# Attention block on one core: one 128-row split of q and k per half on each engine, with DMA moving the parts

## The chip, the cores and the metric

The kernel runs on one core of one Trainium2 chip. The metric is the device time of the launch in microseconds (us); less is better. Engines are named as in the profile: PE is TensorE (its weight loads are PEld), DVE is VectorE, ACT is ScalarE, POOL is GpSimd, SP is SyncE, which here only issues DMAs.

## The reference

For each of 16 images, x has 512 channels by 1024 tokens. What is computed, cut to what matters:

```python
qkv = (xt @ W_qkv + b_qkv).reshape(B, N, 8, 192)        # xt: 16 x 1024 x 512
q, k, v = jnp.split(qkv, 3, axis=-1)                    # 64 wide each
attn = softmax(jnp.einsum('bihd,bjhd->bhij', q, k) * 64 ** -0.5)
res = einsum('bhij,bjhd->bihd', attn, v).reshape(B, N, 512) @ W_out + b_out + xt
y = relu6(w_guide @ mean_over_tokens(res))              # 128 wide, per image
y = relu6(batch_norm(w_fuse @ y))                       # 512 wide, per image
out = res + y                                           # y added to every token
```

All of it is float32. The kernel holds each matmul operand as a high part and a low part (the value minus its rounded high part) and adds the products, so each of q and k has two parts too.

## The kernel before

**Stages.** An image has 8 heads; a head h has 16 units u (two halves of 512 queries, 8 key blocks of 128 each). In a unit PE makes the scores of one key block (two matmuls, L1075 and L1076, into one of two banks `ps_s`), then the two products with v of the unit three before (`values`, L1089 with `p_hi`, L1094 with `p_lo`), then one matmul for the row maxima of the next head (`row_max`, L1047, into the single bank `ps_m`), and then pieces of other work that `beside(h, u)` lists: the projections `qk` of coming heads, the transposes `shift`, the denominators `den`, the output projection `out`. ACT takes two exponentials per unit (`p_hi` L645, `p_raw` L659), POOL makes `p_lo` from them (L484), DVE sums the exponentials (L872) and reduces the row maxima (L817). Between images stands a seam (`SEAM`), in which PE makes v of the next image and row maxima of its head 0. Where the text below numbers images, heads and units, it counts from 0.

**What sets the order.** All orders are written out by hand: each engine walks the same units, takes what is due in each, and waits on semaphores. Nothing overtakes on an engine, SP's DMA issues included.

**q and k.** `qk` projects 128 rows at once into a bank of `ps_p`: q in rows 0 to 63, k in rows 64 to 127. For half 0 of a coming head this ends in u=15, for half 1 in u=5. ACT then writes the high parts with two operations of 64 rows: k into the lower half of `k_twice` (L584) and q into the upper half of `q_both` (L586). DVE writes the low parts, also with two: q's into the lower half of `q_both` (L796, one or two units later) and k's into `k_low` (L803, another unit later). SP copies k's high part to the upper half of `k_twice` (`twice`, L354). `row_max` multiplies `q_both` (128 rows) by `k_twice`; `scores` adds `k_low` times `q_shift`.

**The reciprocal's round trip.** At u=15 SP, after `twice`, writes the reciprocal of the half-0 denominators to DRAM (L384), waits for that write, and reads it back spread over 64 rows (L388). POOL's `normalise` (L499) waits for that read. It stands in POOL's order at u=3 of the next head, behind that unit's `p_lo`. In heads 2, 4 and 6 ACT has `split_res` (L635) at u=4, which waits for the same `normalise`; POOL then makes `res_lo` (L506).

**Head 3.** At u=1 to 4 SP issues four loads of 512 KB into `acc` (L315). Behind them in its order is the row of maxima for half 1 (`shift_operand`, L370), which `scores` needs at u=8.

**x.** The next image's x comes in eight chunks: five through the single buffer `x_raw`, in heads 6 and 7, split by ACT (L555) and DVE (L751), and three in the seam through `p_raw`, split by ACT and POOL. `guide_t` and `fuse_t`, the gate's weights, stay in SBUF all the time.

Of the kernel before, what the change touches and what calls it, by code (L numbers as in the profile page):

```python
# [5 lines left out]
P = 128  # L6
# [53 lines left out]
X_LOAD_AT = {6: (6, 12), 7: (1, 6, 11)}  # L60
X_AT = {6: (10, 15), 7: (4, 9, 14)}
# [5 lines left out]

SET_UP_AT = {(0, 7): "guide", (0, 8): "fuse", (0, 9): "b_res"}
# [64 lines left out]
def attention_block_kernel(nc, x, w_qkv, b_qkv, w_out, b_out, w_guide, w_fuse, gamma, beta, mean, var, out):  # L133
# [4 lines left out]
    with ExitStack() as ctx:  # L138
# [14 lines left out]
        x_raw = sb("x_raw", [P, HALF])  # L153
# [4 lines left out]
        k_low = sb("k_low", [P, 2, TOK], F32R)  # L158
        q_shift = sb("q_shift", [P, 2, HALF], F32R)
# [17 lines left out]
        guide_t = sb("guide_t", [P, CK, RED])  # L177
        fuse_t = sb("fuse_t", [P, C])
# [10 lines left out]
        y2 = sb("y2", [P, 4, CK])  # L189
        rcp_dram = nc.dram_tensor("rcp_dram", [2, HALF], F32, kind="Internal").ap()  # L190
# [23 lines left out]
        x_loaded = sem("x_loaded")  # L214
# [17 lines left out]
        k_hi_done = sem("k_hi_done")  # L232
# [30 lines left out]
        k_in = [sem("k_in0"), sem("k_in1")]  # L263
        shift_in = [sem("shift_in0"), sem("shift_in1")]
# [26 lines left out]
        n_x_dma = last(X_BESIDE, 16)  # L291
        n_shift_dma = last(HEADS, 32)
        n_head_dma = last(HEADS, 16)
# [8 lines left out]
        guide_raw, fuse_raw = res[:, 0, :], res[:, 1, :]  # L302
        top_row = q_shift[P - 32:P - 28, :, 0:P]
# [8 lines left out]
        def _(sp):  # L312
# [76 lines left out]

            def store(b, m):  # L390
                sp.wait_ge(y_done, b * CK + m + 1)
                sp.dma_start(out_v[b][:, m, :], acc[:, m, :]).then_inc(stored[m], 16)

            def attention(b, first, end, prev):
                for g in range(first, end):
# [5 lines left out]
                    for item in beside(h, u):  # L401
                        if item[0] == "shift":
                            shift_operand(b, item[1], item[2])
                        if whole(item):
                            twice(b, item[1], item[2])
                    for of, half in due(DEN, h, u):
                        spread_den(b, of, half)
                    for of, half in due(RCP, h, u):
                        spread_rcp(b, of, half)
                    if prev and h == 2 and u in STORE_AT:  # L410
# [11 lines left out]
            def seam(b):  # L422
                for item in SEAM:
                    if item[0] == "qk":
                        twice(b + 1, 0, item[1])
# [8 lines left out]
                    if item[0] == "qk early":  # L434
                        twice(b + 1, 1, 0)

            for half in range(2):
                twice(0, 0, half)
            copy_q(0, 0, 0)
            shift_operand(0, 0, 0)  # L440
            twice(0, 1, 0)
# [102 lines left out]
        def _(act):  # L544
# [5 lines left out]
            def split_x(b, j):  # L550
                if j < X_BESIDE:
                    act.wait_ge(x_loaded, n_x_dma(b - 1, j))
                else:
# [694 lines left out]
```

## Time and profile before

| | us |
|---|---|
| median of 3 runs | 4657.88 (4656.56 to 4662.64) |
| the profiled execution, its time | 4653.48 |
| its span, first to last instruction | 4651.7 |
| PE busy | 4265.5 (92%) |
| DVE busy | 3803.1 (82%) |
| ACT busy | 3306.2 (71%) |
| POOL busy | 3174.1 (68%) |

The granted TensorE clock is 0.989 of full over the span. The busy shares are means over stages with different limits, and PE's matmuls are pipelined, so that its busy share holds stalls too. Of the chain that ended last, PE has 49%, waits that the profile names no cause for 19%, DVE 15%, ACT 9% and POOL 7%. The DMA engines are busy for a sixth of the span.

### The profile page before, as it was taken

Reading aid. Unit: us, or ns where it says so; the run is one execution under the profiler, and the core shown is the slowest. Engines: PE = TensorE matmul, PEld = TensorE weight load, DVE = VectorE, ACT = ScalarE, POOL = GpSimd, SP = SyncE. Lnnn points to the kernel's source line nnn. Section 1 sums busy time; section 2 is a strip of 40 time slices with the busy share of each in tenths; the row PEclk is TensorE's granted clock in tenths of the full one; section 3 lists DMA queues with packets and bytes.
Section 4 is the critical chain, followed back from the end, with each engine's and each line's share of the span. In section 5 each row is a group of like instructions: output and inputs, shape, how many; then the busy total and the mean of one; then the engine's idle time right before and its main releaser. Section 6 shows DMA issues by size and latency. Waiting matters only on the chain.

```text
span 4651.7 us, 78632 instructions
## 1 busy us (share of the span) xinstructions
PE 4265.5 (92%) x17448; PEld 3157.7 (68%) x17448; DVE 3803.1 (82%) x6368; ACT 3306.2 (71%) x6089; POOL 3174.1 (68%) x2489
## 2 busy tenths in 40 slices
PE   7999999999999999999999999999999999999997
PEld 5666666666766667666666666666666666666665
DVE  6878878788787887878878788787887878888786
ACT  5767767677676776767767677676776767767676
POOL 3867757677576775767757677676775767767676
PEclk9999999999999999999999999999999999999999
DMA  2111112121121211212112121111211112111121
GB/s 73 44 41 59 33 32 63 39 60 33 32 62 40 60 34 30 62 40 62 33 30 63 36 62 40 31 56 38 63 41 40 48 35 62 41 40 48 35 61 37
DMA packets 180045, 213.70 MB, mean 46 GB/s; under 512 B 95408, under 2 KB 96944, under 8 KB 179504
## 3 DMA queue, kind: packets, MB, share of 16 engines
q1 hardware_dynamic: 162224, 176.27, 14.1%
q10 hardware_dynamic: 17280, 31.46, 2.2%
q8 instruction: 187, 3.06, 0.3%
q14 instruction: 354, 2.90, 0.3%
HBM read 105.40 MB, written 34.08 MB: 30 GB/s over the span
## 4 chain that ended last, share of the span: by engine, by line
PE 49%; issue 19%; DVE 15%; ACT 9%; POOL 7%; ACTq 1%; DVEq 0%; DMA 0%; POOLq 0%; SPq 0%
PE ps_p L1015 10%; PE ps_m L1047 6%; PE ps_p L998 6%; PE ps_s L1075 6%; PE ps_s L1076 6%; PE ps_o L1089 5%; PE ps_o L1094 5%; DVE top_half L817 4%; DVE ps_t L872 4%; POOL p_lo L484 3%; PE ps_s L1033 3%; ACT p_raw L659 2%; DVE k_low L803 2%; POOL res L499 2%; DVE q_both L796 1%
## 5 line engine op out<-in xcount | busy, mean ns | idle before, releaser
L484 POOL TENSOR_TENSOR p_lo<-p_raw,p_hi 128x512 fp32r<-128x512 f32 x1792 | 2313.9, 1299 | 1104.0 <-ACT p_raw L659 1025.6
L817 DVE TENSOR_REDUCE top_half<-ps_m 128x1 f32<-128x512 f32 x2048 | 1404.5, 686 | 294.5 <-PE ps_m L1047 282.6
L645 ACT ACTIVATE p_hi<-ps_s 128x512 fp32r<-128x512 f32 x2048 | 1219.5, 595 | 589.0 <-PE ps_s L1076 543.8
L872 DVE TENSOR_TENSOR ps_t<-ps_t,p_raw 128x512 f32<-128x512 f32 x1536 | 1062.9, 692 | 135.8 <-ACT p_raw L659 126.0
L659 ACT ACTIVATE p_raw<-ps_s 128x512 f32<-128x512 f32 x1792 | 1065.7, 595 | 0.0
L1047 PE MATMUL ps_m<-k_twice,q_both 128*128 128x512 f32 x2048 | 877.6, 429 | 169.2 <-DVE top_half L817 139.1
L1075 PE MATMUL ps_s<-q_both,k_twice 128*128 128x512 f32 x2048 | 827.6, 404 | 55.9 <-issue 28.9
L1089 PE MATMUL ps_o<-p_hi,vv 128*128 128x512 f32 x2048 | 817.6, 399 | 0.0
L1094 PE MATMUL ps_o<-p_lo,vv 128*128 128x512 f32 x2048 | 814.3, 398 | 2.3 <-POOL p_lo L484 2.2
L1076 PE MATMUL ps_s<-q_shift,k_low 65*128 65x512 f32 x2048 | 815.1, 398 | 0.0
L1047 PEld LDWEIGHTS ps_m<-k_twice,q_both 128*128 128x128 f32 x2048 | 387.2, 189 | 503.0 <-DVE top_half L817 369.1
L1075 PEld LDWEIGHTS ps_s<-q_both,k_twice 128*128 128x128 f32 x2048 | 388.0, 189 | 196.9 <-ACT ps_t L659 60.1
L499 POOL TENSOR_TENSOR res<-res,side 64x512 f32<-64x512 f32 x256 | 329.2, 1286 | 200.8 <-DMA side<-rcp_dram 182.4
L1094 PEld LDWEIGHTS ps_o<-p_lo,vv 128*128 128x128 f32 x2048 | 392.3, 192 | 97.5 <-POOL p_lo L484 8.8
L1089 PEld LDWEIGHTS ps_o<-p_hi,vv 128*128 128x128 f32 x2048 | 392.0, 191 | 88.5
L1015 PE MATMUL ps_p<-x_hi,wqkv_hi 128*128 128x512 f32 x1024 | 409.1, 400 | 44.1 <-DVE wqkv_lo L760 24.3
L1076 PEld LDWEIGHTS ps_s<-q_shift,k_low 65*128 65x128 f32 x2048 | 388.2, 190 | 79.9
L1015 PE MATMUL ps_p<-x_lo,wqkv_hi 128*128 128x512 f32 x1024 | 421.7, 412 | 0.0
L1015 PE MATMUL ps_p<-x_hi,wqkv_lo 128*128 128x512 f32 x1024 | 404.5, 395 | 0.0
L490 POOL TENSOR_TENSOR sum_lo<-p_sum,sum_hi 128x512 fp32r<-128x512 f32 x256 | 337.2, 1317 | 66.7 <-ACT sum_hi L608 66.7
L796 DVE SCALAR_TENSOR_TENSOR q_both<-ps_p,b_qk,q_both 64x512 fp32r<-64x512 f32 x256 | 190.6, 745 | 149.7 <-ACT q_both L586 143.9
L998 PE MATMUL ps_p<-res_hi,wout_hi 128*128 128x512 f32 x506 | 216.3, 427 | 82.2 <-ACT side L629 48.0
(105 smaller groups left out, 5664.5 us busy)
## 6 DMA issues: line engine op xcount, KB each, us to landing
acc<-in_x_dram SPq DMA_DIRECT2D x66, 512.0 KB, 5.8
k_twice<-k_twice SPq DMA_DIRECT2D x256, 128.0 KB, 2.2
q_shift<-q_both SPq DMA_DIRECT2D x256, 128.0 KB
side<-rcp_dram SPq DMA_DIRECT2D x256, 128.0 KB, 3.2
out_dram<-acc SPq DMA_DIRECT2D x64, 512.0 KB, 3.5
x_raw<-in_x_dram ACTq DMA_DIRECT2D x75, 256.0 KB, 2.9
p_raw<-in_x_dram ACTq DMA_DIRECT2D x45, 256.0 KB, 4.2
q_shift<-q_shift SPq DMA_DIRECT2D x256, 2.0 KB
```

The source lines that it names most:

```text
L484: nc.gpsimd.tensor_tensor(out=p_lo[:, g % LO_BUFS, :], in0=p_raw[:, g % RAW_BUFS, :], in1=p_hi[:, g % HI_BUFS, :].bitcast(F32), op=ALU.sub ...
L645: nc.scalar.activation(p_hi[:, g % HI_BUFS, :], ps_s[:, g % SCORE_BANKS, :], ACT.Exp, scale=SCALE).then_inc(p_hi_done, 1)
L659: nc.scalar.activation(raw, ps_s[:, g % SCORE_BANKS, :], ACT.Exp, scale=SCALE).then_inc(p_raw_done, 1)
L817: nc.vector.tensor_reduce(out=top_half[:, 4 * half + block, kh:kh + 1], in_=ps_m[:, :], op=ALU.max, axis=AX_X).then_inc(max_done, 1)
L872: nc.vector.tensor_tensor(out=p_sum[:, :] if kt == KT - 1 else ps_t[:, :], in0=ps_t[:, :], in1=p_raw[:, g % RAW_BUFS, :], op=ALU.add).then ...
L998: done = mm(to, a, c, start=(i == 0), stop=(i == n - 1))
L1015: done = mm(ps_p[:, half, :], *terms[i], start=(i == 0), stop=(i == len(terms) - 1))
L1047: mm(ps_m[:, :], q_both[:, h % 2, first:first + P], k_twice[:, h % 2, half_cols[kh]], start=True, stop=True).then_inc(max_ps, 1)
L1075: mm(to, k_twice[:, h % 2, keys], q_both[:, h % 2, half_cols[half]], start=True, stop=False)
L1076: mm(to, k_low[0:DK + 1, h % 2, keys], q_shift[0:DK + 1, half, :], start=False, stop=True).then_inc(score_ps, 1)
L1089: mm(to, vv[:, kt, h, :], p_hi[:, g % HI_BUFS, :], start=(kt == 0), stop=False)
L1094: mm(to, vv[:, kt, h, :], p_lo[:, g % LO_BUFS, :], start=False, stop=(kt == KT - 1)).then_inc(pv_ps, 1)
```

## The change

ACT now makes both high parts in one operation of 128 rows, into `q_both` (q's in rows 0 to 63, k's for the time being in rows 64 to 127). SP copies k's high part from there to both halves of `k_twice` (`spread_high`, two DMAs). DVE makes both low parts in one operation of 128 rows, into a new tile `qk_low`, in the unit where q's low part was made. SP then copies k's low part to `k_low` and, once the copies of the high part have landed, q's low part to the lower half of `q_both` (`spread_low`, two DMAs that end `low_out`). `row_max` waits for `low_out` where it waited for DVE. Before the next use of `qk_low` DVE waits for `low_out` too.

`x_raw` gives its place to `qk_low`. The gate's two weight tiles become one, `gate_w`, of two halves; x's five chunks pass through these two halves in turn, at other units than before, and the weights are kept in DRAM (`gate_dram`) and loaded back in each image at the start of head 0.

```diff
-X_LOAD_AT = {6: (6, 12), 7: (1, 6, 11)}
-X_AT = {6: (10, 15), 7: (4, 9, 14)}
+X_LOAD_AT = {6: (4, 8, 13), 7: (2, 5)}
+X_AT = {6: (10, 15), 7: (3, 8, 14)}
...
-            def twice(b, h, half):
-
-                sp.wait_ge(k_hi_done, n_qk(b, 2 * h + half))
+            def spread_high(b, h, half):
+
+                sp.wait_ge(qk_hi_done, n_qk(b, 2 * h + half))
                 cols = (h % 2, half_cols[half])
-                sp.dma_start(k_twice[(slice(0, DK), *cols)].bitcast(F32),
-                             k_twice[(slice(DK, P), *cols)].bitcast(F32)).then_inc(k_in[half], 16)
+                for to in (slice(0, DK), slice(DK, P)):
+                    sp.dma_start(k_twice[(to, *cols)].bitcast(F32),
+                                 q_both[(slice(DK, P), *cols)].bitcast(F32)).then_inc(k_in[half], 16)
+
+            def spread_low(b, h, half):
+
+                i = 2 * h + half
+                cols = (h % 2, half_cols[half])
+                sp.wait_ge(qk_lo_done, n_qk(b, i))
+                sp.dma_start(k_low[(slice(0, DK), *cols)].bitcast(F32),
+                             qk_low[DK:P, :].bitcast(F32)).then_inc(low_out, 16)
+                sp.wait_ge(k_in[half], n_k_dma(b, h))
+                sp.dma_start(q_both[(slice(DK, P), *cols)].bitcast(F32),
+                             qk_low[0:DK, :].bitcast(F32)).then_inc(low_out, 16)
...
+            def load_gate_w(b):
+
+                sp.wait_ge(x_lo_dve, n_x_dve(b, X_BESIDE - 1))
+                sp.dma_start(gate_w[:, :, :], gate_dram).then_inc(gate_in, 16)
...
                         if whole(item):
-                            twice(b, item[1], item[2])
+                            spread_high(b, item[1], item[2])
+                            spread_low(b, item[1], item[2])
...
+                    if prev and (h, u) == GATE_W_AT:
+                        load_gate_w(b)
...
                 act.wait_ge(qk_ps, n_qk(b, 2 * h + half))
                 cols = (h % 2, half_cols[half])
-                nc.scalar.activation(k_twice[(slice(DK, P), *cols)], ps_p[DK:P, half, :], ACT.Identity,
-                                     bias=b_qk[DK:P, h:h + 1]).then_inc(k_hi_done, 1)
-                nc.scalar.activation(q_both[(slice(0, DK), *cols)], ps_p[0:DK, half, :], ACT.Identity,
-                                     bias=b_qk[0:DK, h:h + 1]).then_inc(qk_hi_done, 1)
+                nc.scalar.activation(q_both[(slice(None), *cols)], ps_p[:, half, :], ACT.Identity,
+                                     bias=b_qk[:, h:h + 1]).then_inc(qk_hi_done, 1)
...
+            def qk_lower(b, h, half, prev=True):
+
+                i = 2 * h + half
+                dve.wait_ge(qk_hi_done, n_qk(b, i))
+                if prev or i:
+                    dve.wait_ge(low_out, (b * 2 * HEADS + i) * 32)
+                nc.vector.scalar_tensor_tensor(out=qk_low[:, :], in0=ps_p[:, half, :], scalar=b_qk[:, h:h + 1],
+                                               in1=q_both[:, h % 2, half_cols[half]].bitcast(F32),
                                                op0=ALU.add, op1=ALU.subtract).then_inc(qk_lo_done, 1)
...
                 if i in (0, KT):
-                    pe.wait_ge(qk_lo_done, n_qk(b, 2 * h + half))
-                if i in (0, 4):
-                    pe.wait_ge(k_in[kh], n_head_dma(b, h))
+                    pe.wait_ge(low_out, n_low_dma(b, 2 * h + half))
+                if i == 4:
+                    pe.wait_ge(k_in[1], n_k_dma(b, h))
...
+                if u == 4:
+                    pe.wait_ge(low_out, n_low_dma(b, 2 * h + 1))
...
+                pe.wait_ge(gate_in, loads * 16)
                 pe.wait_ge(avg_done, n_one(b, 0))
```

On SP, from u=15 of head 2 to u=1 of head 3, the kernel before has this in a row (semaphores waited for in brackets; `rcp_dram` is the reciprocal's place in DRAM, `side` where it comes back, L364 copies q's high part into `q_shift`):

```order
L354 DMA k_twice<-k_twice 64x512 [waits k_hi_done]
L384 DMA rcp_dram<-rcp_sp 128x4 [waits rcp_done]
L387 REGISTER_ALU
L388 DMA side<-rcp_dram 64x512 [waits rcp_out]
L361 REGISTER_ALU
L364 DMA q_shift<-q_both 64x512 [waits score_ps]
L315 ISA [waits stored0]
L315 DMA acc<-in_x_dram 128x1024
```

On SP at the same place the kernel after has:

```order
L360 DMA k_twice<-q_both 64x512 [waits qk_hi_done]
L360 DMA k_twice<-q_both 64x512
L368 DMA k_low<-qk_low 64x512 [waits qk_lo_done]
L370 REGISTER_ALU
L371 DMA q_both<-qk_low 64x512 [waits k_in0]
L401 DMA rcp_dram<-rcp_sp 128x4 [waits rcp_done]
L404 REGISTER_ALU
L405 DMA side<-rcp_dram 64x512 [waits rcp_out]
L378 REGISTER_ALU
L381 DMA q_shift<-q_both 64x512 [waits score_ps]
L320 ISA [waits stored0]
L320 DMA acc<-in_x_dram 128x1024
```

The reciprocal's write and read, and all that follow, now stand behind two DMAs that wait for DVE and for the copies of the high part.

On DVE, from u=0 to u=2 of a head, the kernel before has (`res` is the join of half 0, L864 the low part of the first exponentials):

```order
L852 TENSOR_TENSOR res<-ps_o,side 64x512
L864 TENSOR_TENSOR p_lo<-ps_t,p_hi 128x512
L817 TENSOR_REDUCE top_half<-ps_m 128x1
L796 SCALAR_TENSOR_TENSOR q_both<-ps_p,b_qk,q_both 64x512
L872 TENSOR_TENSOR ps_t<-ps_t,p_raw 128x512
L817 TENSOR_REDUCE top_half<-ps_m 128x1
L803 SCALAR_TENSOR_TENSOR k_low<-ps_p,b_qk,k_twice 64x512
L872 TENSOR_TENSOR ps_t<-ps_t,p_raw 128x512
```

On DVE at the same place the kernel after has:

```order
L878 TENSOR_TENSOR res<-ps_o,side 64x512
L890 TENSOR_TENSOR p_lo<-ps_t,p_hi 128x512
L843 TENSOR_REDUCE top_half<-ps_m 128x1
L830 SCALAR_TENSOR_TENSOR qk_low<-ps_p,b_qk,q_both 128x512
L898 TENSOR_TENSOR ps_t<-ps_t,p_raw 128x512
L843 TENSOR_REDUCE top_half<-ps_m 128x1
L898 TENSOR_TENSOR ps_t<-ps_t,p_raw 128x512
```

The low parts are made at the place of q's, and the operation one unit later is gone.

On SP, in the seam, from the projection of head 1's half 0 on, the kernel before has (L370 is the row of maxima for head 0, the last of its operands that `scores` waits for):

```order
L388 DMA side<-rcp_dram 64x512 [waits rcp_out]
L352 REGISTER_ALU
L354 DMA k_twice<-k_twice 64x512 [waits k_hi_done]
L370 DMA q_shift<-q_shift 1x4x128 [waits top_row_done]
L364 DMA q_shift<-q_both 64x512 [waits qk_hi_done]
```

On SP at the same place in the seam the kernel after has:

```order
L405 DMA side<-rcp_dram 64x512 [waits rcp_out]
L357 REGISTER_ALU
L360 DMA k_twice<-q_both 64x512 [waits qk_hi_done]
L360 DMA k_twice<-q_both 64x512
L368 DMA k_low<-qk_low 64x512 [waits qk_lo_done]
L370 REGISTER_ALU
L371 DMA q_both<-qk_low 64x512 [waits k_in0]
L387 DMA q_shift<-q_shift 1x4x128 [waits top_row_done]
```

The row of maxima moves behind the four copies and their two waits.

## Rows read from the trace of the kernel before

**Rows 1.** Waits of the whole run: engine, line, releaser, us in total, times, longest.

```profile
PEld ps_m L1047 <- DVE top_half L817: 369.1, 638, 2.5
ACT res_hi L635 <- POOL res L499: 119.2, 87, 7.6
PEld ps_p L1015 <- DVE x_lo L751: 17.3, 15, 1.2
```

**Rows 2.** Groups of instructions: form, count, busy us, mean ns of one, idle before.

```profile
L837 DVE SCALAR_TENSOR_TENSOR acc<-ps_p,acc 128x512 f32<-128x512 f32 x122 | 83.3, 683 | 2.0 <-PE ps_p L998 1.1
```

**Rows 3.** DMA issues of the whole run: count, KB each, median us to landing.

```profile
k_twice<-k_twice SPq DMA_DIRECT2D x256, 128.0 KB, 2.2
side<-rcp_dram SPq DMA_DIRECT2D x256, 128.0 KB, 3.2
```

**Rows 4.** Timeline, image 6, head 6: start, us, engine, line, idle before and its releaser.

```profile
1975.60 0.69 ACT L584 ACTIVATE k_twice<-ps_p,b_qk 64x512 fp32r<-64x512 f32 x1 [0.52 <-PE ps_p L1015]
...
1976.31 0.51 SPq L354 DMA_DIRECT2D k_twice<-k_twice  x1
...
1976.86 0.58 SPq L384 DMA_DIRECT2D rcp_dram<-rcp_sp  x1
...
1979.44 0.46 SPq L388 DMA_DIRECT2D side<-rcp_dram  x1
...
1980.08 0.74 DVE L796 SCALAR_TENSOR_TENSOR q_both<-ps_p,b_qk,q_both 64x512 fp32r<-64x512 f32 x1
...
1984.96 1.28 POOL L499 TENSOR_TENSOR res<-res,side 64x512 f32<-64x512 f32 x1 [0.16 <-POOL p_lo L484]
...
1986.36 0.63 ACT L635 ACTIVATE res_hi<-res 128x512 fp32r<-128x512 f32 x1 [1.59 <-POOL res L499]
...
1991.37 0.49 PE L998 MATMUL ps_p<-res_hi,wout_hi 128*128 128x512 f32 x1 [1.16 <-ACT side L629]
```

**Rows 5.** Timeline, image 6, head 5: the same columns.

```profile
1948.45 0.46 SPq L388 DMA_DIRECT2D side<-rcp_dram  x1
...
1954.46 1.29 POOL L499 TENSOR_TENSOR res<-res,side 64x512 f32<-64x512 f32 x1
...
1955.71 2.54 POOL L484 TENSOR_TENSOR p_lo<-p_raw,p_hi 128x512 fp32r<-128x512 f32 x2
...
1958.96 0.40 PE L1094 MATMUL ps_o<-p_lo,vv 128*128 128x512 f32 x1
...
1959.87 0.50 PE L998 MATMUL ps_p<-res_hi,wout_hi 128*128 128x512 f32 x1 [0.28 <-ACT side L629]
```

**Rows 6.** Timeline of SP's DMA issues, image 6, head 3.

```profile
1884.50 1.99 SPq L315 DMA_DIRECT2D acc<-in_x_dram  x4
1891.04 0.65 SPq L370 DMA_DIRECT2D q_shift<-q_shift  x1
```

**Rows 7.** Stretches in head 3: us, busy of five engines, PEclk, DMA share, GB/s.

```profile
1891.50:1892.50 1.00, 1.00 (x6) 0.80 (x5) 1.00 (x3) 0.97 (x3) 0.86 (x1) 1.00 0.33 133
```

**Rows 8.** Timeline of PE, image 6, head 3: first scores of unit 8.

```profile
1894.71 0.39 PE L1075 MATMUL ps_s<-q_both,k_twice 128*128 128x512 f32 x1
```

**Rows 9.** Timeline of SP's DMA issues, seam between images 6 and 7.

```profile
2038.82 1.78 SPq L354 DMA_DIRECT2D k_twice<-k_twice  x1
...
2067.05 0.46 SPq L354 DMA_DIRECT2D k_twice<-k_twice  x1
2068.05 0.65 SPq L370 DMA_DIRECT2D q_shift<-q_shift  x1
```

**Rows 10.** Timeline of PE, the same seam: row maxima, and the first scores.

```profile
2043.98 0.39 PE L1047 MATMUL ps_m<-k_twice,q_both 128*128 128x512 f32 x1
...
2056.21 0.50 PE L1047 MATMUL ps_m<-k_twice,q_both 128*128 128x512 f32 x1 [0.31 <-DMA k_twice<-k_twice]
...
2070.06 0.50 PE L1047 MATMUL ps_m<-k_twice,q_both 128*128 128x512 f32 x1 [2.03 <-DVE top_half L817]
...
2072.04 0.39 PE L1075 MATMUL ps_s<-q_both,k_twice 128*128 128x512 f32 x1
```

More of the change, by code:

```diff
@@ L212, in attention_block_kernel @@
         set_chain = sem("set_chain")
-        x_loaded = sem("x_loaded")
+        x_loaded = [sem(f"x_loaded{j}") for j in range(X_BESIDE)]
+        gate_kept = sem("gate_kept")
+        gate_in = sem("gate_in")
         x_seam_loaded = [sem(f"x_seam_loaded{j}") for j in range(2 * CK - X_BESIDE)]
@@ L409, in attention @@
                         spread_rcp(b, of, half)
+                    if prev and (h, u) == GATE_W_AT:
+                        load_gate_w(b)
+                    if not prev and (h, u) == GATE_KEPT_AT:
+                        keep_gate_w()
                     if prev and h == 2 and u in STORE_AT:
@@ L424, in seam @@
                     if item[0] == "qk":
-                        twice(b + 1, 0, item[1])
+                        spread_high(b + 1, 0, item[1])
+                        spread_low(b + 1, 0, item[1])
                         if item[1] == 0:
@@ L434, in seam @@
                     if item[0] == "qk early":
-                        twice(b + 1, 1, 0)
+                        spread_high(b + 1, 1, 0)
+                        spread_low(b + 1, 1, 0)
             for half in range(2):
-                twice(0, 0, half)
+                spread_high(0, 0, half)
+                spread_low(0, 0, half)
             copy_q(0, 0, 0)
             shift_operand(0, 0, 0)
-            twice(0, 1, 0)
+            spread_high(0, 1, 0)
+            spread_low(0, 1, 0)
             attention(0, 0, FIRST, False)
@@ L890, in attention @@
                     for half, at in enumerate(QK_LOW):
-                        for part, low in enumerate((q_low, k_lower)):
-                            for item in beside(*divmod(g - at - part, UNITS)) if g >= at + part else []:
-                                if whole(item) and item[2] == half:
-                                    low(b, item[1], half)
+                        for item in beside(*divmod(g - at, UNITS)) if g >= at else []:
+                            if whole(item) and item[2] == half:
+                                qk_lower(b, item[1], half)
                     if has_next and g and (g - 1) % UNITS in X_AT.get((g - 1) // UNITS, ()):
@@ L1123, in shared, with gate1 @@
                     reader[item[4]] = (out_done, n_out(b, out_i(*item[1:4])))
-            def gate1(b):
+            def gate1(b, loads):
+                pe.wait_ge(gate_in, loads * 16)
                 pe.wait_ge(avg_done, n_one(b, 0))
@@ L1140, in tail_item @@
                     free(0)
-                    gate1(b)
+                    gate1(b, loads)
                     reader[0] = (y1_done, n_one(b, 0))
```

59 lines of the change are left out of this document (25 added, 34 removed).

## The prediction

> **What bounds the kernel now.** I read the waits of the whole run first. PE is the engine that is nearly full, so what counts is what holds PE. Its largest wait is the row maxima's: one bank, so the next matmul waits until DVE has reduced the last, 369 us at its weight loads [rows 1]. DVE is late there because it makes other things in between, the low parts of q and k among them. That speaks for the change. The second thing to see is small in the list and decides, I think: ACT waits 119 us, up to 7.6 us at a time, for POOL's `normalise` [rows 1]. So `normalise` already lies on a path that ends late, in the heads where ACT has `split_res`. Then I read one head of each kind by its timeline, because the waits don't say what is next in line.
>
> **What the change takes away.** ACT: one operation of 0.69 us of two [rows 4]. DVE: one operation of two; the 64-row one takes 0.74 [rows 4], and a 128-row one of the same kind 0.683 [rows 2], so the merged one costs 0.68 to 0.74; I take 0.69, the row of 128. Both happen twice per head. In u=0 to 4 PE would gain at most about 1.4 us per head by this (0.69 of ACT ahead of the second score matmul, 0.69 of DVE ahead of the row maxima), if nothing else became late.
>
> **What it adds: SP's order.** SP issues four DMAs per half where it issued one, 0.55 us apart (the distance of the first two issues in rows 4). The issue time itself hides, SP idles. But SP stands still in `spread_low` until DVE has made the low parts, and the reciprocal's write and read stand behind that. Head 6 of image 6, in its own times: ACT begins q and k at 1975.60. The low operation began at 1980.08 and begins 0.69 earlier, 1979.39, and ends at 1980.08. Then two issues of 0.55: the reciprocal's write goes out at 1981.18 instead of 1976.86, **4.3 us later**. The copies of the high part have landed by then (issued by 1976.84, landing 2.2 us [rows 3]). The read follows its write as before, 4.3 later, at 1983.74 instead of 1979.44, and takes 3.2 to land [rows 3]: 1986.94. `normalise` began at 1984.96 [rows 4], held by POOL's own order. So it is 2.0 late here. In this head the write took 2.58 us until the read, in head 5 less, so I take 1.7 for the mean.
>
> Who waits for that depends on the head.
>
> *Heads 2, 4 and 6.* ACT's `split_res` waits at 1986.36 already [rows 4]; it moves by 1.7. Behind it on ACT stand the exponentials, the merged operation for half 1, which gives 0.69 back, and the copy of the denominator, for which PE's output projection waits (1.16 us at 1991.37 [rows 4]). So that matmul moves by 1.7 - 0.69 = **+1.0**. Three heads: +3.0 per image. Bounds: 0.5 to 1.5 each.
>
> *Heads 1 and 5.* No `split_res`, only POOL's lag. Head 5: the read goes from 1948.45 to 1952.75, lands at 1955.95, and `normalise` moves from 1954.46 to there, 1.5 late [rows 5]. POOL's pair of `p_lo` took 2.54, so 1.27 each; unit 4's is done 1.25 + 1.27 after `normalise` began, at 1958.5. PE used it at 1958.96 [rows 5]. With the gain above PE would stand there at about 1957.6 and now waits to 1958.5: of 1.4 us 0.45 is left. Behind it PE issues the maxima and then the output projection, which waited for ACT's denominator until 1959.87. ACT is earlier now, so it starts at 1958.5 + 0.46 = 1958.96: **-0.9** here, and I take -0.8. Two heads: -1.6. Bounds: -0.2 (a slower read) to -1.4 (POOL hidden).
>
> *Head 3.* SP's four 512 KB loads begin at 1884.50 and stand behind the read; 4.3 later they begin at 1888.80. Their data still moved in the stretch to 1892.50 (DMA share 0.33 [rows 7]), so it now moves until about 1896.8. The row of maxima for half 1 was issued at 1891.04 [rows 6], just before that end, and PE needed it at 1894.71 [rows 8]. Issued at about the same time, it now finds four to six us of loads ahead of it on the same engines. If it has to queue, it lands about 0.6 after them, 1897.4: **+2.7**. If small packets get through, this head gains like head 5, -0.8. The trace has no case of it: the k copy issued 0.8 later landed in the usual time, when the loads were nearly through.
> The Trainium skill says (*DMA: Bandwidth & Descriptors*, section "Queues, rings and completion order") that on each engine descriptors are consumed in ring order, and that SP has one ring on each engine. By that rule the row queues, and +2.7 holds; without it the sum below would be 56 us less. I give the rule most of the chance, since nothing in the trace speaks against it.
>
> *The seam.* Three places. First: the k copy of the next image's head 0 goes out at 2038.82, and its issue takes 1.78 there [rows 9]. The second copy follows at 2040.60 and lands 2.2 later, 2042.8; only then q's low part goes, and lands at 2045.0, where the first row maxima stood at 2043.98 [rows 10]: +1.0, and with the three chunks of x that are loaded just then I take +1.6. Behind those maxima are the denominators and ACT's last chunk, for which half 1's projection waits, so the delay stays. Second: half 1's maxima waited 0.31 for the copy at 2056.21 [rows 10]; the second copy is 0.5 later: +0.5. Third: the 2.03 us wait at 2070.06 [rows 10] shrinks by DVE's missing operation. But the row of maxima, issued at 2068.05, now stands behind the copies: issued 2067.55, landed 2069.75, then q's low part until 2070.3, the row at 2070.3, landing about 2.1 later (a copy inside SBUF takes 2.2 [rows 3]), 2072.4. The scores stood at 2072.04 [rows 10]: what DVE gives is lost, +0.4. Sum **+2.5** per seam, bounds +1.0 to +3.5.
>
> *x in two halves.* In head 7 the projection waits for DVE's chunk four, 17.3 us in 15 images [rows 1], about -1.1 at the most; chunk four is split two units earlier now. I take **-0.9** per seam. ACT's loads move into waits and cost nothing; the cover is ACT's idle time, and without it each is 0.3. The 512 KB of gate weights go out at the start of head 0, two heads before `gate1`; hidden. PE's new wait at u=4 asks for what landed in the head before. The first image's copy of the weights to DRAM is one DMA beside everything.
>
> **How the numbers follow.** Per image +3.0 - 1.6 + 2.7 = +4.1; the projection in head 0, which waited for k's low part, gets some of it back, and so does head 2's: I take 0.6 off, +3.5. Times 16 images: 56. Per seam +2.5 - 0.9 = +1.6, times 15: 24. Sum +80 on the profiled execution's 4653.5 (span 4651.7, 1.8 around it), which lies 4.4 below the median of the runs: 4734. All that happens late in u=0 to 8 stays, as PE is nearly full behind it.
>
> **Rivals.**
> 1. *The lag hides it; the operations saved win.* If `normalise` is late by less than 0.7 instead of 1.7 (the read lands sooner, or POOL itself is later), the even heads come out at zero or just below, heads 1 and 5 gain 1.4 each, and head 3 costs 1.5: -2.8 + 1.5 - 0.6 = -1.9, times 16, and the seam at its low end, +1.0 - 1.1: together about -32, **4622**. For it: POOL's lag of three units, and DVE as the largest wait. Against it: rows 4 show ACT waiting for `normalise` now, with no slack at all. It decides from 0.7 us on. 0.17.
> 2. *The row of maxima doesn't queue behind the loads.* All else as forecast, head 3 at -0.8: 80 - 56 = +24, **4678**. 0.13.
> 3. *The copies are slower than they were alone.* Four DMAs of 128 KB in a row, beside loads and stores, land in 3 us and not 2.2: `normalise` 2.5 late (even heads +1.8, odd ones 0), head 3 +3.5, the seam +3.5 with no gain by x: (5.4 + 3.5 - 0.6) times 16 and 3.0 times 15: +178, **4831**. Against it: a DMA share of a sixth over the run. 0.12.
> That the merged operations cost as much as two I leave at 0.02: the 128-row form has its price in rows 2.
>
> The forecast has the rest, 0.56. The range reaches to rival 1's neighbourhood, where half of it is left out, and most of the way to rival 3: 4640 to 4800. About 0.2% is what a measurement here can tell from no change, 9 us. Faster: rival 1 with a little of rival 2's lower side, 0.17. Same: 0.07, between rivals 1 and 2. Slower: 0.76.
>
> **What would show it.** In the profile of after: POOL's `normalise` with a wait for the DMA from `rcp_dram` in heads 1 to 6, not in the seam alone; ACT's wait before `split_res` well over 119 us in sum; in head 3 PE idle before the first scores of unit 8, by more than 2 us; in the seam PE waiting for a DMA before the first row maxima, and before the first scores. PE's wait for DVE's row maxima should shrink by a third or more whatever the time does. ACT's and DVE's busy time each fall by about 175 us. I would be wrong if `normalise` starts without a DMA wait, or if the row in head 3 arrives in time.

## The result, and the profile after

The changed kernel takes 4898.86 us (median of 4 runs, 4898.70 to 4905.74), the kernel before 4657.22 (4 runs): a ratio of **1.052, 95% interval 1.0502 to 1.0539**. It is slower, as forecast, but by 242 us and not by 80, and outside the range. The profiled execution's span went from 4651.7 to 4903.9 us. Of the runs below, one execution of run 2 (5204.86 us) and one of run 11 (4654.81) were in a slower state of the chip, at a lower granted clock, and stay out of the ratios.

First the page of the changed kernel, part 1.

```profile
span 4903.9 us, 79526 instructions
## 1 busy us (share of the span) xinstructions
PE 4335.6 (88%) x17448; PEld 3275.9 (67%) x17448; DVE 3596.2 (73%) x6112; ACT 3148.8 (64%) x5833; POOL 3154.4 (64%) x2489
```

DVE and ACT do less, 207 and 157 us: the merging does what it says. PE does the same 17448 matmuls and is busy 70 us longer, and its mean granted clock fell from 0.989 to 0.951. That number has no place in the prediction's sum.

Then the waits of the whole run (who waits at which line, for whom: us in all, times, longest), where [rows 1] stood before.

```profile
POOL res L534 <- DMA side<-rcp_dram: 434.0, 113, 12.9
...
PEld ps_m L1070 <- DVE top_half L843: 251.1, 441, 2.7
ACT res_hi L667 <- POOL res L534: 249.6, 82, 8.1
PE ps_p L1125 <- ACT q_shift L631: 142.8, 48, 4.4
...
PE ps_s L1100 <- DMA q_shift<-q_shift: 86.5, 31, 4.9
```

Of the kernel before, two lines that [rows 1] doesn't show:

```profile
POOL res L499 <- DMA side<-rcp_dram: 182.4, 16, 12.2
PE ps_p L1100 <- ACT q_shift L599: 7.6, 14, 1.1
```

PE's wait for DVE's maxima fell from 369 to 251 us. In its place three others have grown: `normalise` (L534) waits for the reciprocal from DRAM 113 times where it waited 16 times, ACT's `split_res` for `normalise` 250 us (119 before), and 48 times, once in each of the three even heads 2, 4 and 6 of 16 images, PE's denominator (L1125) for ACT, 143 us where it was 8.

Head 6 of image 6, by the timeline; [rows 4] has the same place before, which began 111.49 us earlier.

```profile
2087.09 0.69 ACT L618 ACTIVATE q_both<-ps_p,b_qk 128x512 fp32r<-128x512 f32 x1 [0.52 <-PE ps_p L1038]
2087.81 1.16 SPq L360 DMA_DIRECT2D k_twice<-q_both  x2
2090.90 0.74 DVE L830 SCALAR_TENSOR_TENSOR qk_low<-ps_p,b_qk,q_both 128x512 fp32r<-128x512 f32 x1
2091.67 0.46 SPq L368 DMA_DIRECT2D k_low<-qk_low  x1
2092.24 0.53 SPq L371 DMA_DIRECT2D q_both<-qk_low  x1
2092.81 0.59 SPq L401 DMA_DIRECT2D rcp_dram<-rcp_sp  x1
2096.46 0.46 SPq L405 DMA_DIRECT2D side<-rcp_dram  x1
...
2099.48 1.26 POOL L534 TENSOR_TENSOR res<-res,side 64x512 f32<-64x512 f32 x1 [3.75 <-DMA side<-rcp_dram]
2100.86 0.63 ACT L667 ACTIVATE res_hi<-res 128x512 fp32r<-128x512 f32 x1 [5.42 <-POOL res L534]
...
2102.64 0.26 ACT L631 ACTIVATE q_shift<-ps_p 4x128 fp32r<-4x128 f32 x1
2102.93 0.69 ACT L618 ACTIVATE q_both<-ps_p,b_qk 128x512 fp32r<-128x512 f32 x1
2102.95 0.50 PE L1125 MATMUL ps_p<-sum_hi,ones 128*128 128x512 f32 x1 [4.38 <-ACT q_shift L631]
```

The chain reads downwards: SP waits for DVE (2088.97 to 2091.67), the two low copies go out, and only then the reciprocal's write, whose read follows 3.65 us later. `normalise` and `split_res` come 3.0 us later in the head than before. ACT's copy of the maxima row (L631), which stands behind `split_res` and frees the bank that PE needs, comes late with it, and PE stands still for 4.38.

Head 3 and the seam behind it, SP's and ACT's issues and the PE rows that end the waits ([rows 6, 8] and [rows 9, 10] before):

```profile
1991.75 1.99 SPq L320 DMA_DIRECT2D acc<-in_x_dram  x4
1993.79 0.66 SPq L387 DMA_DIRECT2D q_shift<-q_shift  x1
1994.56 1.57 SPq L360 DMA_DIRECT2D k_twice<-q_both  x2
...
2002.74 0.46 SPq L371 DMA_DIRECT2D q_both<-qk_low  x1
```

```profile
2001.81 0.77 PE L1100 MATMUL ps_s<-q_both,k_twice 128*128 128x512 f32 x1 [3.97 <-DMA q_shift<-q_shift]
```

```profile
2156.24 1.13 SPq L360 DMA_DIRECT2D k_twice<-q_both  x2
2156.49 1.65 ACTq L604 DMA_DIRECT2D p_raw<-in_x_dram  x3
...
2162.95 0.46 SPq L371 DMA_DIRECT2D q_both<-qk_low  x1
...
2166.53 0.79 PE L1070 MATMUL ps_m<-k_twice,q_both 128*128 128x512 f32 x1 [7.65 <-DMA q_both<-qk_low]
```

In head 3 the row of maxima (L387) is issued 2.0 us behind the first of the four loads of `acc`, where before it came 6.5 us behind, and reaches PE 8 us later. The copies of k behind it (1994.56) have landed only when SP goes on, at 2002.74. In the seam the same copies meet ACT's three loads of x, and `q_lo` goes out 6.7 us behind the first of them.

The table puts this into one figure per head: us from the first score matmul (L1100) of a head to that of the next, the mean of images 1 to 13 of the profiled execution; the seam runs from the last unit's scores to the next image's first. The last column counts the matmuls per image that started while the trace's clock record stood at half. The other rows belong to the experiments; they come from several chips, and on the slowest of them (runs 1 to 4) the kernel before took 4678.0 us, some 1.3 us an image more than here.

| run | h0 | h1 | h2 | h3 | h4 | h5 | h6 | h7 | seam | image | at half |
|---|---|---|---|---|---|---|---|---|---|---|---|
| before | 28.4 | 33.5 | 31.5 | 34.1 | 32.1 | 31.0 | 32.4 | 26.0 | 38.8 | 287.8 | 12 |
| after | 27.1 | 31.8 | 33.4 | 40.6 | 33.7 | 30.5 | 35.4 | 26.3 | 45.4 | 304.3 | 59 |
| SP's order | 26.9 | 31.8 | 30.6 | 35.0 | 31.1 | 30.4 | 31.3 | 26.4 | 45.3 | 288.8 | 24 |
| acc by ACT | 26.9 | 31.9 | 33.3 | 37.8 | 34.1 | 30.2 | 35.3 | 26.7 | 47.0 | 303.0 | 56 |
| seam | 27.2 | 32.5 | 33.3 | 40.1 | 33.7 | 30.5 | 35.3 | 26.5 | 39.8 | 298.9 | 46 |
| x alone | 28.5 | 33.3 | 31.5 | 34.1 | 32.2 | 31.0 | 32.6 | 26.2 | 40.0 | 289.3 | 20 |
| waits alone | 28.5 | 36.4 | 36.5 | 41.1 | 36.1 | 33.6 | 37.1 | 26.0 | 39.7 | 314.9 | 73 |
| filler, first | 27.1 | 32.2 | 38.1 | 37.9 | 37.6 | 31.2 | 39.2 | 26.1 | 44.8 | 314.3 | 43 |
| filler, second | 27.0 | 32.0 | 33.9 | 38.2 | 32.8 | 31.3 | 33.4 | 26.1 | 43.8 | 298.2 | 11 |
| both cures | 27.2 | 32.0 | 30.6 | 34.5 | 31.1 | 30.0 | 32.0 | 26.3 | 40.4 | 284.1 | 19 |
| both cures, again | 27.2 | 32.1 | 30.6 | 35.4 | 30.8 | 30.0 | 31.7 | 26.3 | 41.3 | 285.5 | 22 |
| all three | 27.2 | 31.6 | 30.7 | 40.2 | 31.7 | 29.6 | 31.8 | 26.5 | 40.6 | 289.8 | 33 |
| copies first | 27.2 | 32.2 | 30.7 | 35.4 | 31.5 | 30.0 | 31.5 | 26.6 | 42.1 | 287.2 | 27 |
| copies between | 27.2 | 31.9 | 30.6 | 35.8 | 30.7 | 30.0 | 32.0 | 26.4 | 40.1 | 284.8 | 24 |

Ratios below are to the kernel before on the same chip, with their 95% interval; that kernel lay between 4658.9 and 4678.0 us there. The changed kernel itself was not run again beside them: "below the changed kernel" means against its ratio of 1.052, and the one kernel that was run on two chips (run 8) moved by 0.006 between them, some 30 us.

### The profile page after: what moved, and what is told of

It is laid out like the page before. It is cut to its first block, busy times and chain, and to the rows that moved or that the text cites. A ratio compares the mean times of both kernels' runs of the same rounds, so it can differ in the third digit from the quotient of the medians.

```text
span 4903.9 us, 79526 instructions
## 1 busy us (share of the span) xinstructions
PE 4335.6 (88%) x17448; PEld 3275.9 (67%) x17448; DVE 3596.2 (73%) x6112; ACT 3148.8 (64%) x5833; POOL 3154.4 (64%) x2489
## 4 chain that ended last, share of the span: by engine, by line
PE 52%; DMA 14%; issue 12%; DVE 7%; POOL 5%; ACT 5%; SPq 3%; ACTq 1%; DVEq 0%; POOLq 0%
PE ps_p L1038 8%; PE ps_p L1021 7%; PE ps_m L1070 7%; PE ps_s L1100 6%; PE ps_s L1101 6%; PE ps_o L1119 6%; PE ps_o L1114 6%; DMA k_twice<-q_both 4%; PE ps_s L1056 4%; DMA rcp_dram<-rcp_sp 3%; DMA side<-rcp_dram 3%; POOL p_lo L519 3%; DMA q_shift<-q_shift 2%; DVE top_half L843 2%; POOL res L534 2%
## 5 line engine op out<-in xcount | busy, mean ns | idle before, releaser
L1100 PE MATMUL ps_s<-q_both,k_twice 128*128 128x512 f32 x2048 | 846.8, 413 | 122.5 <-DMA q_shift<-q_shift 86.5
L1119 PE MATMUL ps_o<-p_lo,vv 128*128 128x512 f32 x2048 | 834.5, 407 | 57.4 <-POOL p_lo L519 56.3
L1114 PE MATMUL ps_o<-p_hi,vv 128*128 128x512 f32 x2048 | 836.2, 408 | 0.0
L1101 PE MATMUL ps_s<-q_shift,k_low 65*128 65x512 f32 x2048 | 835.5, 408 | 0.0
L534 POOL TENSOR_TENSOR res<-res,side 64x512 f32<-64x512 f32 x256 | 328.1, 1282 | 450.7 <-DMA side<-rcp_dram 434.0
L1100 PEld LDWEIGHTS ps_s<-q_both,k_twice 128*128 128x128 f32 x2048 | 400.0, 195 | 257.5 <-issue 107.2
L1114 PEld LDWEIGHTS ps_o<-p_hi,vv 128*128 128x128 f32 x2048 | 404.1, 197 | 92.0
L1101 PEld LDWEIGHTS ps_s<-q_shift,k_low 65*128 65x128 f32 x2048 | 401.3, 196 | 82.7
L623 ACT ACTIVATE vv<-ps_s 128x512 fp32r<-128x512 f32 x128 | 76.5, 598 | 344.7 <-PE ps_s L1056 344.5
L861 DVE TENSOR_TENSOR acc<-ps_p,acc 128x512 f32<-128x512 f32 x384 | 262.4, 683 | 1.6
```

Source lines behind the costliest of these rows:

```text
L534: nc.gpsimd.tensor_tensor(out=res[rows(h), half, :], in0=res[rows(h), half, :], in1=side[rows(h), :], op=ALU.mult).then_inc(norm_done, 1)
L1100: mm(to, k_twice[:, h % 2, keys], q_both[:, h % 2, half_cols[half]], start=True, stop=False)
L1101: mm(to, k_low[0:DK + 1, h % 2, keys], q_shift[0:DK + 1, half, :], start=False, stop=True).then_inc(score_ps, 1)
L1114: mm(to, vv[:, kt, h, :], p_hi[:, g % HI_BUFS, :], start=(kt == 0), stop=False)
L1119: mm(to, vv[:, kt, h, :], p_lo[:, g % LO_BUFS, :], start=False, stop=(kt == KT - 1)).then_inc(pv_ps, 1)
```

## Experiments

**1. SP's order alone.** The changed kernel; the low copies are held back until the reciprocal (unit 15, `LOW0_AT`) and the denominator (unit 6, `LOW1_AT`) are out.

```diff
                         if whole(item):
                             spread_high(b, item[1], item[2])
-                            spread_low(b, item[1], item[2])
+                            late.append(item)
...
                     for of, half in due(RCP, h, u):
                         spread_rcp(b, of, half)
+                    while late and u in (LOW0_AT, LOW1_AT):
+                        item = late.pop()
+                        spread_low(b, item[1], item[2])
```

> The changed kernel with another order on SP and nothing else: at unit 15 the reciprocal's write and read are issued ahead of the two low copies of half 0, and at unit 6 the spread of the denominator ahead of the two low copies of half 1. Theory (order on SP): most of the loss comes from small transfers that stand on SP behind a copy that waits, so the +2.0, +1.6 and +3.0 us of heads 2, 4 and 6 go (6.6 us an image), and as the loads of acc are issued some 2.5 us earlier, about 3 us of head 3's +6.6 go too: 9 us an image, 4755 us, POOL's wait for side back from 434 us to about 200 us. Rival (the parts themselves): the loss is that two more copies have to land and that every landing is slower with more copies under way, whatever the order: 4880 us or more, POOL's wait for side above 380 us.

Measured: **0.9994 (0.9984 to 1.0003)**: not 144 but some 245 us come back (heads 2, 4 and 6 by 2.8, 2.6 and 4.1 us where 6.6 in all was expected, head 3 by 5.6 where it was 3). Image 6, head 6 (which begins at 1975.06), and the wait of the whole run:

```profile
1975.97 1.16 SPq L361 DMA_DIRECT2D k_twice<-q_both  x2
1977.17 0.88 SPq L402 DMA_DIRECT2D rcp_dram<-rcp_sp  x1
1979.06 0.74 DVE L835 SCALAR_TENSOR_TENSOR qk_low<-ps_p,b_qk,q_both 128x512 fp32r<-128x512 f32 x1
1979.36 0.46 SPq L406 DMA_DIRECT2D side<-rcp_dram  x1
1979.87 0.60 SPq L369 DMA_DIRECT2D k_low<-qk_low  x1
...
1984.04 1.29 POOL L539 TENSOR_TENSOR res<-res,side 64x512 f32<-64x512 f32 x1 [0.16 <-POOL p_lo L524]
```

```profile
POOL res L539 <- DMA side<-rcp_dram: 194.8, 18, 13.4
```

The reciprocal's read goes out ahead of both low copies, 4.3 us behind the head's start instead of 9.6. `normalise` stands behind POOL's own work again, as in [rows 4]. Every head but 3 and 7 is now faster than before the change; the seam, which this edit doesn't touch, keeps its +6.5.

**2. The loads of acc on ACT's queue**, in the changed kernel.

```diff
-                sp.dma_start(acc[:, m, :], x_v[b][:, m, :]).then_inc(acc_loaded[m], 16)
...
+                act.dma_start(acc[:, m, :], x_v[b][:, m, :]).then_inc(acc_loaded[m], 16)
```

> The changed kernel with the four 512 KB loads of acc in head 3 issued by ACT on its own queue instead of by SP; nothing else. Theory A (order within SP's queue): the shift row and the k copies of head 3 lose about 3.5 us of the 7 us that they take now, since they stand in a queue with no load ahead: head 3 falls from 40.6 to about 37 us, 4843 us. Theory B (the 16 DMA engines themselves are full): the copies are as slow behind loads of another queue, head 3 stays above 40 us, 4890 to 4910 us.

Measured: 1.0425 (1.0402 to 1.0449), some 44 us below the changed kernel, little more than the 30 us by which chips differ. By the number (head 3 at 37.8 us) theory A comes nearer, by the trace it doesn't hold: ACT issues the loads earlier, and PE's wait moved from unit 8 (4.2 us) to unit 4 (4.2 us), where the row maxima now wait for `q_lo`'s copy. Run 9 shows it again, and more of it.

**3. The seam alone**: ACT's loads of x three items later, the row of maxima ahead of head 1's low copies.

```diff
                     if prev and item == ("pv", STEPS - 1):
                         bottom(b, HEADS - 1, 1, True)
+                    if prev and item == ("v", 1, 1):
                         load_x_seam(nb)
...
                     if item[0] == "shift":
                         shift_operand(b + 1, 0, 0)
+                        spread_low(b + 1, 1, 0)
                     if item[0] == "qk early":
                         spread_high(b + 1, 1, 0)
-                        spread_low(b + 1, 1, 0)
```

> The changed kernel with two edits in the seam: ACT issues the three x loads some 3 us later, behind its third eviction of v, when the first k copies should have landed, and SP issues the shift row of half 0 ahead of the low copies of head 1. Theory (collisions): the first k copies land in some 2.5 us instead of 5 to 6, the first row maximum comes 2.5 us earlier, and the scores' wait for the shift row (1.8 us a seam) goes: 3.5 us a seam or more of its +6.6, 4845 us. Rival (the copies' chain itself is that long: k, then q_lo, with ACT, DVE and SP in between): less than 1 us a seam, 4885 to 4905 us.

Measured: 1.0411 (1.0386 to 1.0436), 51 us below the changed kernel; the seam falls by 5.6 us, within the forecast (3.5 or more). The same seam as above, which begins at 2121.93:

```profile
2127.01 1.83 SPq L360 DMA_DIRECT2D k_twice<-q_both  x2
...
2130.67 0.46 SPq L371 DMA_DIRECT2D q_both<-qk_low  x1
...
2131.35 1.35 ACTq L604 DMA_DIRECT2D p_raw<-in_x_dram  x3
2132.92 0.50 PE L1071 MATMUL ps_m<-k_twice,q_both 128*128 128x512 f32 x1 [0.44 <-DMA q_both<-qk_low]
```

`q_lo` goes out 3.7 us behind the first copy instead of 6.7, and PE waits 0.44 us instead of 7.65. Which of the two edits gives how much isn't shown.

**4. x alone**: the kernel before with only x's way through the gate's place.

> The kernel before with only the second half of the change: x's chunks pass through the place of the gate's weights, with the weights kept in DRAM and loaded again each image; q and k split as before. Theory: this half costs little, 4650 to 4672 us (the prediction gave it -0.9 us an image). Rival: the weights' reload and the moved x loads are a good part of the loss: 4700 us or more.

Measured: 1.0004 (0.9992 to 1.0016). This half costs nothing that can be measured, and gains nothing either: by the interval at most 0.16%, some 0.5 us an image. The profiled execution's seam is 1.2 us longer than the kernel before has it in the table, but it ran on the slower chip, so that this isn't shown to be a cost.

**5. The waits alone**: the kernel before, with the change's two waits on SP.

```diff
                 sp.dma_start(k_twice[(slice(0, DK), *cols)].bitcast(F32),
                              k_twice[(slice(DK, P), *cols)].bitcast(F32)).then_inc(k_in[half], 16)
+                sp.wait_ge(qk_lo_done, n_qk(b, 2 * h + half))
+                sp.dma_start(tiny[...], ident[0:1, 0:16]).then_inc(tiny_in, 16)
+                sp.wait_ge(k_in[half], n_head_dma(b, h))
+                sp.dma_start(tiny[...], ident[1:2, 0:16]).then_inc(tiny_in, 16)
```

> The kernel before with the change's two waits on SP and none of its transfers: behind each copy of k, SP waits for the low part of k from DVE and then for the copy's landing, each followed by a transfer of 64 bytes to a place that nobody reads. q and k are split as before. Theory (SP's order): the waits alone hold up the reciprocal, so heads 2, 4 and 6 lose some 1.5 to 3 us each and head 3 some 3 us, 9 to 12 us an image, a ratio of 1.03 (1.02 to 1.045). Rival (the 128 KB copies load the DMA engines): without them the waits cost little, a ratio below 1.01.

Measured: **1.0897 (1.0867 to 1.0928)**, more than the change itself, and three times the loss that was expected. Head 6 of image 6 (begins at 2163.05):

```profile
2169.84 0.76 DVE L810 SCALAR_TENSOR_TENSOR k_low<-ps_p,b_qk,k_twice 64x512 fp32r<-64x512 f32 x1
...
2170.78 0.25 SPq L359 DMA_DIRECT2D tiny<-ident  x1
...
2171.56 0.35 SPq L390 DMA_DIRECT2D rcp_dram<-rcp_sp  x1
...
2176.95 1.26 POOL L506 TENSOR_TENSOR res<-res,side 64x512 f32<-64x512 f32 x1 [4.46 <-DMA side<-rcp_dram]
...
2180.26 0.50 PE L1107 MATMUL ps_p<-sum_hi,ones 128*128 128x512 f32 x1 [4.33 <-ACT q_shift L606]
```

It is the chain of the changed kernel, link for link, with none of its 128 KB copies added. So the waits alone are enough for a loss of this kind; its size is not the change's. The delay is larger: k's low part is made a unit later here than the merged one, and the write goes out 8.5 us behind the head's start instead of 5.9. DVE and ACT also save nothing here; how much that makes isn't shown.

**6. Filler, first try.** The changed kernel with matmuls that nobody reads in five of PE's waits.

> The changed kernel with idle matmuls (128x512, into the bank of the row maxima, read by nobody) put into five waits of PE in each image: 10, 12 and 16 ahead of the denominator in heads 2, 4 and 6, 16 ahead of the scores of unit 8 in head 3, 20 ahead of the seam's first row maximum, each row a little shorter than the wait there (2.7, 3.3, 4.2, 4.2 and 5.2 us). The waits and transfers stay as they are. Theory (the clock is half of the loss): the changed kernel starts 918 matmuls at half clock, 427 ns apart instead of 232, against 207 before; with PE busy through the waits the clock stays up, the 485 us at half clock fall below 200, and the time falls by 60 to 140 us, a ratio of 1.022 to 1.039. Rival (half-clock matmuls lie in time that is lost anyway): the granted clock rises and the time stays, a ratio of 1.047 or more.

Measured: 1.0868 (1.0840 to 1.0896): a miss. In heads 2, 4 and 6 the rows had to wait for DVE's maximum and ran behind the wait. In head 3 and the seam they lay inside it, and there the time fell, head 3 from 40.6 to 37.9 us.

**7. Filler, second try**: in the even heads into the second output bank.

> The filler run again, with the rows for heads 2, 4 and 6 moved: there they wrote into the bank of the row maxima, had to wait for VectorE's maximum of the same unit, and so ran behind the wait instead of in it (the gap ahead of them was still 4.2 to 4.5 us). Now they write into the second output bank, which is free since unit 4. In head 3 and the seam, where the rows lay in the wait, the half clock was gone (7.9 and 7.1 us an image down to 0.1 and 0) and head 3 fell by 2.75 us, the seam by 0.6. Theory (the clock is a part of the loss in every long wait): heads 2, 4 and 6 lose their 12 us at half clock and about half of the 5 us that their 25 half-clock matmuls cost, and with head 3 and the seam the image falls by 5 to 8 us, to 296 to 299 us: a ratio of 1.022 to 1.035. Rival (only head 3 pays for the clock): 301 us, a ratio of 1.042 or more.

Measured: **1.0322 (1.0304 to 1.0340)**, 92 us below the changed kernel (75 to 109 by the two intervals), with 1164 matmuls more. Stretches of head 3 of image 6 (us, busy of PE, PEld, DVE, ACT, POOL, granted clock, DMA share, GB/s): the wait, then the 4 us behind it, first of the changed kernel, then of the filler run.

```profile
1997.00:2001.80 4.80, 0.84 (x4) 0.38 (x3) 1.29 (x2) 0.00 (x0) 3.05 (x3) 0.96 0.96 296
2001.80:2005.80 4.00, 3.99 (x10) 3.13 (x11) 1.48 (x3) 1.08 (x2) 0.00 (x0) 0.50 0.34 76
```

```profile
1956.80:1961.60 4.80, 4.71 (x21) 3.41 (x20) 1.29 (x2) 0.15 (x1) 3.25 (x3) 1.00 0.93 267
1961.60:1965.60 4.00, 3.61 (x16) 2.72 (x16) 1.90 (x4) 1.84 (x4) 0.00 (x0) 1.00 0.23 55
```

The wait is there in both, with the DMA engines nearly full in both. Behind it the changed kernel runs 10 matmuls in 4 us at half clock (1.2 GHz), the filler run 16 at full. Over the run its mean clock is that of the kernel before, 0.989. The wait and its transfers stay; what goes is the half clock behind it. The idle matmuls have a price of their own: heads 2 and 5 are some 0.4 and 0.8 us longer with them than without.

**8 and 9. Both cures (1 and 3) together, and with 2 as well.**

> The changed kernel with both cures together: SP's order of the first run (reciprocal and denominator ahead of the low copies) and the two seam edits of the third. The first took the image from 304.3 us to 288.8, the seam edits took the seam from 45.4 to 39.8 us. If the losses lie apart, the gains add: an image of some 283.3 us against 287.8 before, 70 us less than before in all, a ratio to before of 0.985. If they overlap (the seam's transfers take the clock or the queue of head 0 again), the ratio stays at 0.995 or above.

> The run beside it (both cures) with the loads of acc on ACT's queue as well. With the reciprocal first, head 3 takes 35.0 us against 34.1 before; if what is left there is the k copies behind the loads in SP's queue, it falls to about 34 us and the ratio to 0.982. If ACT loses by the four issues what SP wins (head 3's first half rose by 0.4 us when ACT issued them), the ratio is that of the run beside it or up to 0.005 above.

Measured: both cures 0.9941 (0.9909 to 0.9973), and again on another chip, beside run 11:

> The kernel with both cures again, on the same chip as the run beside it, since its first six times lay between 4595 and 4658 us (a ratio of 0.994, 0.991 to 0.997): expected 0.990 to 0.996.

there 0.9877 (0.9859 to 0.9894), a little below what was expected. The gains add up to an image of 284 to 285 us; how far the runs of this kernel spread from chip to chip is left open. With the loads on ACT's queue: 1.0115 (1.0080 to 1.0149), a miss. Head 3 went from 34.5 to 40.2 us (the first of ACT's four loads is shown):

```profile
1894.26 0.36 ACTq L594 DMA_DIRECT2D acc<-in_x_dram  x1
...
1900.25 0.53 SPq L369 DMA_DIRECT2D q_both<-qk_low  x1
...
1906.04 0.79 PE L1077 MATMUL ps_m<-k_twice,q_both 128*128 128x512 f32 x1 [5.65 <-DMA q_both<-qk_low]
```

`q_lo`'s copy stands on SP's queue, the loads on ACT's, and it still takes 5.8 us until PE has it, where the changed kernel's median landing of that copy is 2.3. The Trainium skill says the same (*DMA: Bandwidth & Descriptors*, section "Issuing engines are not separate DMA queues"): transfers of all issuing engines run on the same 16 DMA engines. This trace agrees: 5.8 us against 2.3, with the loads on the other queue.

**10 and 11. The seam's copies ahead of the reciprocal, and between its write and its read.** Both start from both cures; the edit is that of run 11, and run 10 has the write and the read (`spread_rcp`) in the place of the read.

```diff
                         spread_high(b + 1, 0, item[1])
+                        if item[1] == 0:
+                            read_rcp(b, HEADS - 1, 0)
                         spread_low(b + 1, 0, item[1])
```

> The kernel with both cures, and in the seam the first two copies of k issued ahead of the reciprocal of head 7's half 0, which waits for VectorE some 2 us behind the moment at which k is there. In the run with both cures the copies were issued at 5.1 to 5.8 us behind the last unit's scores and landed in 3.0 to 3.4 us beside the reciprocal's read; where SP came 0.5 us later, q_lo's copy met the x loads and took 4.2 us instead of 2.2, and the seam 40.6 instead of 38.5. Theory (the order on SP decides the seam too): the copies land some 3 us earlier, no q_lo copy meets the x loads, the seam falls from 40.4 to 38.5 us or less, and the ratio to before to 0.985 to 0.990. Rival (something else holds the seam's row maxima): the seam stays above 40 us and the ratio at 0.994.

> The kernel with both cures, and in the seam the first two copies of k between the write and the read of the reciprocal of head 7's half 0 (ahead of the write, in the run before, they slowed the 512-byte write from 1.4 to 2.6 to 3.3 us, and the low copies came later, not earlier: a seam of 42.1 us). If the place of the small write ahead of the copies is what counts, the write lands in 1.4 us again, the copies start at 3.7 us behind the last unit's scores instead of 5.1, q_lo lands about 1 us earlier than at 10.9 to 11.3, and the seam falls from 40.4 to about 38.5 us: 1.5 to 2 us an image below the run beside it, a ratio lower by 0.005 to 0.007. If the copies slow the read as much as they gain, the seam stays at 40 us or above and the two runs agree within 0.003.

Measured: ahead of both 0.9924 (0.9907 to 0.9940), with the seam at 42.1 us and not 38.5: a miss. Between them **0.9822 (0.9809 to 0.9834)**, against 0.9877 for both cures beside it, the 0.005 that was expected; the seam of the profiled execution went from 41.3 to 40.1, less than expected. That execution took 4599.49 us against a median of 4575.80, so that its trace shows only a part of the gain. The reciprocal in the seam behind image 5, copies ahead and then copies between:

```profile
1744.93 1.12 SPq L361 DMA_DIRECT2D k_twice<-q_both  x2
1746.67 1.18 SPq L402 DMA_DIRECT2D rcp_dram<-rcp_sp  x1
1749.27 0.47 SPq L406 DMA_DIRECT2D side<-rcp_dram  x1
```

```profile
1723.62 0.33 SPq L402 DMA_DIRECT2D rcp_dram<-rcp_sp  x1
1724.36 1.12 SPq L361 DMA_DIRECT2D k_twice<-q_both  x2
1725.64 0.49 SPq L408 DMA_DIRECT2D side<-rcp_dram  x1
```

Behind the copies the write of 2 KB (512 numbers, and not 512 bytes as the expectation has it) holds SP for 2.6 us; ahead of them SP uses its landing time for the copies. This version is the fastest of all: 4575.80 us against 4658.90 of the kernel before beside it.

## Why the prediction was wrong in size

**The mechanism held.** The reciprocal's write was to go out 5.8 us behind the start of head 6 (1981.18 less 1975.40, where the head begins), and went at 5.9 (2092.81 less 2086.89). The waits it named are all there, in the heads it named; only PE's wait for DVE's maxima shrank by 32%, just under the third. Runs 1 and 5 settle it: with the other order the heads alone give the whole 245 us back, though the seam keeps its loss; put into the kernel before, the waits alone are enough, and with their longer delay cost more than the change. The rivals by which it would have been hidden (1), or the row would get through (2), are out. Rival 3 came nearest in time (its sum takes 3.0 for the seam where its text has +3.5; with that it is 4839). For the even heads it doesn't hold: the copies' median landing stayed at 2.2 to 2.3 us. In head 3 and the seam, beside loads, it does: there SP waits up to 7.7 us for copies of k.

**Step that failed: the even heads, "1.7 - 0.69 = +1.0".** They cost +2.0, +1.6 and +3.0. The 1.7 held: in images 1 to 13 `normalise` comes 1.9, 1.3 and 2.5 us later in these heads, 1.9 in the mean. What failed is the subtraction. The 0.69 that ACT saves was taken off in the wrong place: PE's first wait is for its bank, which ACT's copy of the maxima row frees, and that stands ahead of the merged operation (L631 and L618 above). So the delay reaches PE whole. In head 6 of image 6 it is 3.0 and not 2.0, since I took the write's own time as unchanged, 2.58 us, and behind the two low copies it took 3.65.

**Step that failed: head 3, +2.7, measured +6.6.** The row did queue behind the loads: the first half of the head took +3.4, and that term was nearly right. The other +3.2 lie in the second half, where the sum had nothing. They are not the two copies of k that stand in the same queue: in run 7 `q_lo` is issued 8.8 us behind these copies (8.2 in the changed kernel), and the second half is +0.4. They are the half clock behind the row's wait. The loads come late mostly because the reciprocal does: they start 6.8 us behind the head's start before, 10.5 in the changed kernel and 8.1 in run 1, where the first half is back at 17.1 us, as before.

**Step that failed: the seam, +2.5, measured +6.6.** For the meeting with x's loads I took +0.6; run 3 shows that it and the row's order are 5.6, the clock's part with them, which is 1.6 by run 7 (12 matmuls per seam at half clock in the changed kernel, 2 in run 3).

**The term that wasn't there: the clock.** Between the two kernels lie 711 more matmuls at half clock (918 against 207), and they start 427 ns apart instead of 232 (medians of the trace): at most 139 us. Run 7 gives 92 of them back, less what its idle matmuls cost. So of the 242 us between 92 and 139 are the half clock behind the waits, and some 100 to 150 the waits themselves, where the sum had 80. Head 3's second half shows it best: +3.2 us in the changed kernel, +0.4 with the filler.

**x and the small heads.** The -0.9 for x isn't there (run 4). The merged operation on DVE took 0.74 us and not 0.69. Heads 0, 1 and 5 gained 1.3, 1.7 and 0.5, where 0.8 each stood for 1 and 5, and 0.6 for 0 and 2 together. In the trace the sum closes at 16.5 us an image, the clock's part inside each figure: 6.6 for the even heads, 6.6 for head 3, 6.6 for the seam, less 3.2 for heads 0, 1, 5 and 7. The prediction had 3.0, 2.7, 1.6 with x, and less 2.2.

The Trainium skill's rule that the prediction drew on for head 3 (*DMA: Bandwidth & Descriptors*, section "Queues, rings and completion order") agrees with the row's 8 us from issue to PE; run 9 shows that ring order isn't the whole cause, as loads on the other queue held a copy up for 5.8 us.

## What to carry to other kernels

When a DMA queue gets a transfer that waits for a compute engine, read what stands behind it on that queue before counting what the compute engine saves: here letting the reciprocal and the denominator go ahead of the low copies turned 1.052 into 0.9994. In these runs a small transfer that the end waits for belonged ahead of large ones and of waiting ones (runs 1, 10 and 11), and another queue did not take the load off it (runs 2 and 9). And where a wait of TensorE of several us is added, price the matmuls behind it at half clock too; putting idle matmuls in the same wait shows how much that is at least.

## What the hardware showed that was not expected

- Behind head 3's wait of 3.97 us the granted clock stood at 0.50 (10 matmuls in 4.0 us, against 16 at full clock), and with idle matmuls in such waits 92 us of a loss of 242 came back. The half-clock spacing of 427 ns is that of the Trainium skill (*TensorE: Matmul & The Clock Gate*, Part 1, 426.7 ns for 512 columns).
- Beside loads on ACT's queue a copy on SP's took 5.8 us from its issue until PE had it, where such a copy's median landing is 2.3 us (run 9).
- A write of 2 KB took 1.4 us with no copy just ahead of it (run 3's seam, 2124.98 to 2126.39 from write to read) and 2.6 behind two copies of 128 KB issued just ahead of it (run 10).
